# A chunked state-space scan on one core: the product of C with the carried state as three fp32r products of split halves

**Profiler page.** The page is one execution under the profiler, slowest core; times in us unless marked ns, Lnnn a source line. Parts: engine busy times, 40 slices in busy tenths (PEclk is TensorE's granted clock), DMA queues, the critical chain, the costliest instruction groups (busy, mean ns, idle before and its releaser), DMA issues. The chain is left out here.

```text
span 2848.9 us, 65132 instructions
## 1 busy us (share of the span) xinstructions
PE 2472.4 (87%) x22029; PEld 1943.5 (68%) x22029; DVE 2229.2 (78%) x4151; ACT 1767.7 (62%) x3188; POOL 1750.2 (61%) x1484
## 2 busy tenths in 40 slices
PE   4507662999999999999999949999999999999997
PEld 3406652777777777777777737777777777777775
DVE  7798523788888888887888758787878788878887
ACT  2300222777677767777777647776777677767775
POOL 3192673566666666666666626665666666656664
PEclk9755796999999999999999969999999999999999
DMA  5500494400000000000000040000000000000001
GB/s 193 206 7 1 148 214 132 78 11 22 12 23 11 23 12 23 11 22 12 23 11 22 10 173 19 15 19 16 18 15 19 16 19 15 18 16 18 15 18 61
DMA packets 98306, 122.27 MB, mean 43 GB/s; under 512 B 13222, under 2 KB 75344, under 8 KB 97104
## 3 DMA queue, kind: packets, MB, share of 16 engines
q1 hardware_dynamic: 81900, 95.51, 10.5%
q0 software_dynamic: 10256, 13.11, 2.8%
q10 hardware_dynamic: 5780, 9.02, 1.1%
HBM read 83.38 MB, written 42.61 MB: 44 GB/s over the span
## 5 line engine op out<-in xcount | busy, mean ns | idle before, releaser
L1206 POOL TENSOR_TENSOR xdec<-xdt,gr 128x512 f32<-128x512 f32 x258 | 269.4, 1044 | 806.7 <-DVE xdt L1396 806.7
L1389 DVE SCALAR_TENSOR_TENSOR conv<-psX,gr,conv 128x256 f32<-128x256 f32 x1560 | 666.2, 477 | 69.5 <-ACT conv L1283 65.3
L1299 ACT ACTIVATE psSeg<-psSeg 128x512 f32<-128x512 f32 x520 | 302.7, 582 | 483.6 <-PE psSeg L1532 480.3
L1559 PEld LDWEIGHTS psYd<-xdt,dec 128*64 128x64 f32 x8192 | 260.3, 138 | 184.9 <-issue 184.9
L1403 DVE TENSOR_TENSOR dec<-psSeg,CBT_e 128x512 f32<-128x512 f32 x520 | 355.2, 683 | 21.7 <-ACT psSeg L1299 20.9
L1444 DVE TENSOR_TENSOR acc<-acc,psSO 128x256 f32<-128x256 f32 x258 | 108.3, 420 | 307.1 <-PE psSO L1594 307.1
L1223 POOL TENSOR_TENSOR y<-y,zs 128x512 f32<-128x512 f32 x256 | 329.3, 1286 | 20.1
L1220 POOL TENSOR_TENSOR y<-y,xt 128x512 f32<-128x512 f32 x256 | 330.7, 1292 | 0.0
L1559 PE MATMUL psYd<-xdt,dec 128*64 128x64 f32 x8192 | 295.8, 225 | 0.0
L1283 ACT ACTIVATE conv<-psX,gr 128x256 f32<-128x256 f32 x520 | 277.8, 562 | 25.9 <-PE psX L1509 16.8
L1509 PE MATMUL psX<-xn_hi,wx_hi 128*128 128x260 f32 x1048 | 224.7, 296 | 66.6 <-issue 65.3
(11 more groups left out here) (245 smaller groups left out, 5796.7 us busy)
## 6 DMA issues: line engine op xcount, KB each, us to landing
wgu<-in_L_ffn_w_gate_up SPq DMA_DIRECT2D x32, 256.0 KB, 3.0
wst<-in_L_attn_W_in ACTq DMA_DIRECT2D x16, 512.0 KB, 3.7
wst<-in_L_attn_W_out SPq DMA_DIRECT2D x16, 512.0 KB, 3.8
wst<-in_L_attn_W_in SPq DMA_DIRECT2D x16, 512.0 KB, 3.7
gr<-grp_dram SPq DMA_DIRECT2D x18, 272.0 KB, 2.8
grp_dram<-grp SPq DMA_DIRECT2D x1, 4352.0 KB, 14.7
odd_dram<-zrow SPq DMA_DIRECT2D x1, 4224.0 KB, 26.3
segL<-acs_dram SPq DMA_DIRECT2D x264, 12.0 KB
```

The costliest lines, as they stand in the source:

```text
L1206: nc.gpsimd.tensor_tensor(xdec[n % 2][:, :, :], xdt[n % 2][:, :, :], per_head(n, 2), ALU.mult).then_inc(xdec_ok, 1)
L1299: nc.scalar.activation(psSeg[:, :, :], psSeg[:, :, :], ACT.Exp).then_inc(exp_ok, 1)
L1389: nc.vector.scalar_tensor_tensor(cacc[q % 2][:, j, :], x_bank(G, q, j)[:, k:k + SEG], const(q, j, k), cacc[q % 2][:, j, :], ALU.mult, ALU. ...
L1559: mm = nc.tensor.matmul(psYd[t0:t0 + P // 2, h, :], dec[(n // SG) % 2][:, n % SG, h, t0:t0 + P // 2], xdt[n % 2][:, h, :], start=True, sto ...
```

**Timings so far.**

- median of 3 runs: 2850.44 us (2849.47 to 2851.28)
- the profiled execution: 2850.96 us, span 2848.9 us
- TensorE (PE) busy: 2472.4 us, 87% of the span
- VectorE (DVE) busy: 2229.2 us, 78%
- ScalarE (ACT) busy: 1767.7 us, 62%
- GpSimd (POOL) busy: 1750.2 us, 61%
- 590 to 1420 us of the span: PE, DVE, ACT, POOL busy: 807.60, 685.93, 601.07, 544.28 us of 830
- granted clock there: 1.00

**Reference program.**

```python
zxbcdt = hidden_states @ W_in
z, xBC, dt = jnp.split(zxbcdt, [INTER, 2 * INTER + 2 * N], axis=-1)
xBC = silu(causal_conv4(xBC) + conv_b)
x, Bt, Ct = jnp.split(xBC, [INTER, INTER + N], axis=-1)
...
Y_diag = jnp.einsum('bcln,bcsn,bhcls,bcshp->bclhp', Cc, Bc, Lmat, xdt)
states = jnp.einsum('bcln,bhcl,bclhp->bchpn', Bc, decay_states, xdt)
...
new_states = jnp.einsum('bhzc,bchpn->bzhpn', decay_chunk, states)
states_in = new_states[:, :-1]
Y_off = jnp.einsum('bcln,bchpn,bhcl->bclhp', Cc, states_in, state_decay)
y = Y_diag + Y_off + x * D
yf = y * silu(z)
yf = yf * rsqrt(mean(yf * yf) + EPS) * norm_weight
return yf @ W_out
```

**Patch.** C and S get a high half (rounded to fp32r) and a low half (the rest). C is staged through the tiles of S and xt and split once for each sequence, in `change`. S is split in every step but a group's last: ScalarE copies the high half (`state_high`, last in its step but for weight work), GpSimd subtracts for the low half, between its two operations on y. `from_state` waits for the low half and runs three fp32r products, high-high, high-low and low-high, where it ran one f32 product. The halves of S are single tiles, so a split also waits until the product of the step has read them.

```diff
@@ -916,7 +916,7 @@
         hi_lo = lambda name, shape: (sb(name + "_hi", shape, F32R), sb(name + "_lo", shape, F32R))
 
         xn = hi_lo("xn", [P, KT, KC - 1 + L + 1])
-        CT = sb("CT_e", [P, L])
+        CT = hi_lo("CT_e", [P, L])
         Btok, CBT = sb("Btok_e", [P, NC, NS]), sb("CBT_e", [P, NC, P])
         acc = sb("acc", [P, NC, HID])
 
@@ -931,6 +931,7 @@
         xt = two("xt", [P, GH, HD])
         xdt, xdec = two("xdt", [P, GH, HD]), two("xdec", [P, GH, HD])
         S = two("S", [P, GH, HD])
+        Sp = hi_lo("Sp", [P, GH * HD])
         Sd = sb("Sd", [P, GH, HD])
         y = two("y", [P, GH, HD])
         yT = hi_lo("yT", [P, GT, P])
@@ -966,16 +967,17 @@
     NQ, TQ = 4, L // 4
     CQ = NC // NQ
     stage = [a.rearrange("p (k t) -> p k t", k=KT) for a in (flat(xs[0]), flat(xs[1]), flat(zs[0]), flat(zs[1]))]
+    ct_stage = [flat(a) for a in v["S"] + v["xt"]]
     res = [dec[q // 2][:, q % 2, :, :].rearrange("p h l -> p (h l)").rearrange("p (c d) -> p c d", d=HID) for q in range(NQ)]
     halves = [v["wst"][:, 0:512], v["wst"][:, 512:], flat(v["xdt"][0]), flat(v["xdt"][1]), flat(v["xdec"][0]), flat(v["xdec"][1])]
     w_parts = [[w[p][:, k, :] for p in (hi, lo)] for w in (wx, wz) for k in range(KT)]
     rows = lambda a, q: a[(b - 1) * L + q * TQ:(b - 1) * L + (q + 1) * TQ, :].rearrange("(c p) d -> p c d", p=P)
     with ExitStack() as cx:
         ve, rt, r0, r1 = (cx.enter_context(nc.sbuf_tensor(f"f_{n}{b}", [P, NC], F32)) for n in ("ve", "rt", "r0", "r1"))
-        r_in, xn_in = ([s(f"{n}{q}") for q in range(NQ)] for n in ("r_in", "xn_in"))
+        r_in, xn_in, ct_in = ([s(f"{n}{q}") for q in range(NQ)] for n in ("r_in", "xn_in", "ct_in"))
         w_in = [s(f"w0_in{i}") for i in range(len(halves))]
-        g0_in, w_hi, w_lo, xn_hi, xn_lo, f_chain, f_sqrt, f_done, cleared = (s(n) for n in (
-            "g0_in", "w_hi", "w_lo", "xn_hi", "xn_lo", "f_chain", "f_sqrt", "f_done", "cleared"))
+        g0_in, w_hi, w_lo, ct_hi, xn_hi, xn_lo, f_chain, f_sqrt, f_done, cleared = (s(n) for n in (
+            "g0_in", "w_hi", "w_lo", "ct_hi", "xn_hi", "xn_lo", "f_chain", "f_sqrt", "f_done", "cleared"))
         with nc.Block() as block:
             @block.sync
             def _(sp):
@@ -986,6 +988,8 @@
                 if begins:
                     for q in range(NQ):
                         sp.dma_start(stage[q], v["xn_dram"][b][:, :, q * TQ:(q + 1) * TQ]).then_inc(xn_in[q], 16)
+                    for q in range(NQ):
+                        sp.dma_start(ct_stage[q], v["ct_dram"][b][:, q * TQ:(q + 1) * TQ]).then_inc(ct_in[q], 16)
                     for i in range(2 * KT):
                         c0, k = (INTER, 0)[i // KT], i % KT
                         sp.dma_start(halves[i], W_in[k * P:(k + 1) * P, c0:c0 + GC]).then_inc(w_in[i], 16)
@@ -993,7 +997,6 @@
                     for i in range(2):
                         sp.dma_start(halves[2 * KT + i].rearrange("p (t n) -> p t n", n=HID),
                                      W_out[i * 2 * P:(i + 1) * 2 * P, :].rearrange("(t p) n -> p t n", p=P)).then_inc(w_in[2 * KT + i], 16)
-                    sp.dma_start(CT[:, :], v["ct_dram"][b]).then_inc(rest_in, 16)
                     sp.dma_start(Btok[:, :, :], v["btok_dram"][b]).then_inc(rest_in, 16)
                     sp.dma_start(CBT[:, :, :], v["cbt_dram"][b]).then_inc(rest_in, 16)
                 if ends:
@@ -1029,6 +1032,9 @@
                     for i in range(2 * KT):
                         act.wait_ge(w_in[i], 16)
                         nc.scalar.copy(w_parts[i][hi], halves[i]).then_inc(w_hi, 1)
+                    for q in range(NQ):
+                        act.wait_ge(ct_in[q], 16)
+                        nc.scalar.copy(CT[hi][:, q * TQ:(q + 1) * TQ], ct_stage[q]).then_inc(ct_hi, 1)
                     act.wait_ge(g0_in, 16)
                     for t in range(GT):
                         if t % 2 == 0:
@@ -1065,6 +1071,9 @@
                         dve.wait_ge(xn_hi, q + 1)
                         c0 = KC - 1 + q * TQ
                         nc.vector.tensor_tensor(xn[1][:, :, c0:c0 + TQ], stage[q], xn[0][:, :, c0:c0 + TQ], ALU.subtract).then_inc(xn_lo, 1)
+                    for q in range(NQ):
+                        dve.wait_ge(ct_hi, q + 1)
+                        nc.vector.tensor_tensor(CT[lo][:, q * TQ:(q + 1) * TQ], ct_stage[q], CT[hi][:, q * TQ:(q + 1) * TQ], ALU.subtract).then_inc(xn_lo, 1)
                     for t in range(GT):
                         dve.wait_ge(w_hi, 2 * KT + t + 1)
                         nc.vector.scalar_tensor_tensor(wo[lo][:, t, :], out_w(t), norm_w(t), wo[hi][:, t, :], ALU.mult, ALU.subtract).then_inc(xn_lo, 1)
@@ -1072,9 +1081,9 @@
 
 def scan(nc, sem, v, sq):
 
-    (ident, ssq, xn, CT, Btok, CBT, acc, wx, wz, wo, wst, gr, segR, segL, cacc, xs, zs, dec, xt, xdt, xdec, S, Sd, y, yT, junk, flat,
+    (ident, ssq, xn, CT, Btok, CBT, acc, wx, wz, wo, wst, gr, segR, segL, cacc, xs, zs, dec, xt, xdt, xdec, S, Sp, Sd, y, yT, junk, flat,
      psX, psZ, psT, psSO, psSeg, psYo, psYd, STEPS, TURNS, SEGS, HH, TU, CREDIT, OUT_DONE) = (v[n] for n in (
-         "ident ssq xn CT Btok CBT acc wx wz wo wst gr segR segL cacc xs zs dec xt xdt xdec S Sd y yT junk flat "
+         "ident ssq xn CT Btok CBT acc wx wz wo wst gr segR segL cacc xs zs dec xt xdt xdec S Sp Sd y yT junk flat "
          "psX psZ psT psSO psSeg psYo psYd STEPS TURNS SEGS HH TU CREDIT OUT_DONE").split())
     grp_dram, acs_dram, W_in, W_out, o_out, rest_in = (v[n] for n in ("grp_dram", "acs_dram", "W_in", "W_out", "o_out", "rest_in"))
     hi, lo = 0, 1
@@ -1083,11 +1092,11 @@
     s = lambda n: sem(f"e{sq}_{n}")
     x_mm, z_mm, seg_mm, xt_mm, yo_mm, yd_mm, st_mm, yt_mm, op_mm = pe_sems = [s(n) for n in (
         "x_mm", "z_mm", "seg_mm", "xt_mm", "yo_mm", "yd_mm", "st_mm", "yt_mm", "op_mm")]
-    tap0, x_ok, z_ok, exp_ok, xt_ok, yth_ok, sq_ok, wh_ok = act_sems = [s(n) for n in (
-        "tap0", "x_ok", "z_ok", "exp_ok", "xt_ok", "yth_ok", "sq_ok", "wh_ok")]
+    tap0, x_ok, z_ok, exp_ok, xt_ok, yth_ok, sq_ok, wh_ok, sh_ok = act_sems = [s(n) for n in (
+        "tap0", "x_ok", "z_ok", "exp_ok", "xt_ok", "yth_ok", "sq_ok", "wh_ok", "sh_ok")]
     tap, conv, xdt_ok, m_ok, u_ok, v_ok, s_ok, acc_ok, ytl_ok, wol_ok = dve_sems = [s(n) for n in (
         "tap", "conv", "xdt_ok", "m_ok", "u_ok", "v_ok", "s_ok", "acc_ok", "ytl_ok", "wol_ok")]
-    xdec_ok, sd_ok, xD_ok, v2_ok, yf_ok, wl_ok = pool_sems = [s(n) for n in ("xdec_ok", "sd_ok", "xD_ok", "v2_ok", "yf_ok", "wl_ok")]
+    xdec_ok, sd_ok, sl_ok, xD_ok, v2_ok, yf_ok, wl_ok = pool_sems = [s(n) for n in ("xdec_ok", "sd_ok", "sl_ok", "xD_ok", "v2_ok", "yf_ok", "wl_ok")]
     acc_zero = s("acc_zero")
     wst_k = wst[:, :].rearrange("p (k n) -> p k n", k=KT)
     w_in = s("w_in")
@@ -1218,6 +1227,10 @@
                 need(pool, v_ok, at(G, n) + 1)
                 need(pool, xD_ok, at(G, n) + 1)
                 nc.gpsimd.tensor_tensor(y[n % 2][:, :, :], y[n % 2][:, :, :], xt[n % 2][:, :, :], ALU.add).then_inc(v2_ok, 1)
+                if chunk(n) < NC - 1:
+                    need(pool, sh_ok, n_st(G, n))
+                    need(pool, yo_mm, n_yo(G, n))
+                    nc.gpsimd.tensor_tensor(Sp[lo][:, :], flat(S[(n + 1) % 2]), Sp[hi][:, :], ALU.subtract).then_inc(sl_ok, 1)
                 need(pool, v2_ok, at(G, n) + 1)
                 need(pool, z_ok, at(G, n) + 1)
                 nc.gpsimd.tensor_tensor(flat(y[n % 2]), flat(y[n % 2]), zs[(n // SG) % 2][:, n % SG, :], ALU.mult).then_inc(yf_ok, 1)
@@ -1316,6 +1329,13 @@
                 need(act, sq_ok, at(G, n))
                 col = at(G, n) + (sq * (NG + 1) + 1) * NC - 1
                 nc.scalar.activation(junk[:, :], flat(y[(n + 1) % 2]), ACT.Square, accum_out=ssq[:, bass.ds(col, 1)]).then_inc(sq_ok, 1)
+
+            def state_high(G, n):
+
+                if chunk(n) < NC - 1:
+                    need(act, s_ok, n_st(G, n))
+                    need(act, yo_mm, n_yo(G, n))
+                    nc.scalar.copy(Sp[hi][:, :], flat(S[(n + 1) % 2])).then_inc(sh_ok, 1)
 
             def step(G, n):
                 for u in range(2):
@@ -1341,6 +1361,7 @@
                     silu_x(G, n + 4)
                     y_high(G, n)
                     silu_z(G, n + 2)
+                state_high(G, n)
                 if chunk(n) == 0:
                     load_z(group(G, n) + 1)
                 for i in range(2):
@@ -1480,7 +1501,7 @@
                     tap_k(0, q, k)
             x_dt(0, 0)
             dve.wait_ge(acc_zero, 1)
-            dve.wait_ge(rest_in, 48 * (sq + 1))
+            dve.wait_ge(rest_in, 32 * (sq + 1))
             for n in range(SG):
                 for j in range(2):
                     weigh(0, n, j)
@@ -1545,9 +1566,11 @@
             def from_state(G, n):
                 if chunk(n) == 0:
                     return
-                need(pe, s_ok, n_st(G, n - 1))
+                need(pe, sl_ok, n_st(G, n - 1))
```

(6 more changed lines are left out.)

**Outcome.** New time over old: 1.0245, so slower.

The kernel got slower: 2920.39 us median (2917.53 to 2922.48) against 2850.23 us, a ratio of 1.0245 with a 95% interval of 1.0227 to 1.0263, so 70 us more.

The account below looks back on a forecast made before the run. TensorE was taken to bound the scan. A two-step loop through the low half was to add about 43 us, less give-back in first chunks, plus taps and staging: 30 us in sum, 2880 us, 8 in 10 between 2810 and 2925.

Parts of the forecast that it names:

- the copy on ScalarE may push the taps a little further: ScalarE's copy of S's high half was to delay the convolution's first terms slightly; no size was given.
- The wait for the low half: TensorE, ahead of C times S, was to wait about 0.4 us or more for GpSimd's subtraction, ready at 1518.91.
- a loop over two steps: C times S through VectorE, GpSimd and the low half: 17.66 us against 17.32, about 43 us over 128 pairs.
- 0.2 us for handovers: Allowance for passing work between engines within the two-step loop, about 0.2 us of its 17.66.
- The saving of 0.22 us in each step: Three fp32r products at 0.73 us replace TensorE's f32 product of C and S at 0.95; 53 us over 240 steps.
- TensorE bounds the kernel: In the scan TensorE is busy almost without a gap, so it was taken as the limit where the change acts.
- The starts of the sequences: Staging C, done once for each sequence, was to cost a few us.
- Its rival, 2797 us with the split hidden: Idle GpSimd and VectorE move forward as TensorE shortens, keeping the 53 us saving; chance of faster 0.25.

**Why the prediction was wrong.**

It had the direction (slower) and the measured 2920 us lies within its range of 2810 to 2925, but it forecast 30 us more where 70 were measured, and named the wrong cause. That the direction came out was luck in the main: the wait that it was to follow from is worth about 2 us net of the cheaper product, and the main cause was a term that had no price in its sum.

**The main cause: the place of ScalarE's copy.** The kernel before with nothing but that copy added, read by nobody, took 2901.83 us, 52 us more than the kernel before; with the copy of the odd steps moved behind the two first taps of the next step, in a kernel that has the three products, the time was 2851.51 us, ratio 1.0005 to the kernel before (0.9995 to 1.0014). Taps are the terms of the convolution: in each step ScalarE makes the first term for two tiles, called first and second tap here, and VectorE adds the others. The copy of an odd step runs between the last silu(z) and the first tap of the even step. From the first tap on ScalarE is a row without a gap (tap, table load of 1.28 us, exp, second tap), VectorE waits for the second tap and is then busy up to the new S, and TensorE's output product waits for that S: 0.62 us of copy become 0.59 of the first tap, 0.56 of the second, 0.41 of S and 0.33 of the even step. Where a ScalarE copy for the next group's weights stands in the same stretch, the even step loses more: 0.82 us in chunk 4. The prediction saw this as "the copy on ScalarE may push the taps a little further", without a price.

The Trainium skill, "ScalarE: Activation LUTs", What ACT_TABLE_LOAD costs, gives a table load as 1283 ns and a drain of some 1380 ns more. The trace agrees with the first and not with the second: in the kernel before a load starts at 1507.85, right behind the tap, and the exp at 1509.17, 0.04 us after the load's end. The measurement decides.

**The wait for the low half.** The prediction said that GpSimd's subtraction would end after TensorE needs it, and that the wait would close a loop over two steps and lengthen it by 0.34 us, 43 us in all. The first part is right: TensorE waits 0.5 us longer in an odd step. The loop is not: in the kernel with all of the change the odd steps such as chunk 3 take 8.70 us against 8.66, since TensorE had been waiting for ScalarE's copy of x a little later in the same step, ahead of the transposes of y. Here are these weight loads in chunk 3, in the kernel before, in the kernel after, and with the three products but no split of S:

```profile
1521.83 0.42 PEld L1575 LDWEIGHTS psT<-ident,y 128*128 128x128 f32 x4 [0.90 <-ACT xt L1305]
...
1554.53 0.48 PEld L1598 LDWEIGHTS psT<-ident,y 128*128 128x128 f32 x4 [0.55 <-ACT xt L1318]
...
1529.73 0.42 PEld L1593 LDWEIGHTS psT<-ident,y 128*128 128x128 f32 x4 [1.06 <-ACT xt L1314]
```

The 0.5 us is taken up by 0.35 us less of that wait and by the 0.17 us that the product saves. The loop of the prediction, 17.66 us for two steps that took 17.32, counted the 0.35 us as work; without them it is 17.31, an estimate from these lines, and no longer than the two steps. Its 0.2 us for handovers had no row behind it either: the weight load of the product starts 0.06 us after the low half ends. With the copy left out and the subtraction and its wait kept, two plain steps (chunks 6 and 7) took 17.40 us against 17.37.

With the whole split in place but a product that doesn't wait for it, the time was 2918.54 us against the 2920.39 of the change, so the wait is worth about 2 us net of the cheaper product, no more than the noise. The subtraction itself costs little beside the copy: leaving it out, with the copy kept, gave back 12 us (2908.68 against 2920.39), in chunks 1, 4 and 12 above all, the last two of which come behind GpSimd's own weight work. With the copy left out and the subtraction kept the time was 2881.16 us, 39 us less than with both.

**The saving of 0.22 us in each step.** It was 0.17 in the product. But the step that failed is the one behind it, that TensorE bounds the kernel, so that what is taken off TensorE comes off the time. With the three products and no split of S at all, the kernel took 2853.9 us, no faster than before, with 0.17 us less on TensorE in each of 240 steps (41 us); the staging of C, 7 us, is in that time, so the products gained some 3 us, by the difference. In odd steps TensorE then waits that much longer for ScalarE's copy of x (1.06 us in the last line above, against 0.90); in plain even ones 0.12 us is kept, in chunks 4, 8 and 10, with weight work, none. A TensorE that shows 97% busy (807.60 of 830 us) had neighbours with as little slack as itself.

**The starts of the sequences.** Called a few us; the loads and the splitting of C cost 4.7 and 2.1 us, 7 in sum.

**The sum.** Taken one after the other, the copy is 52 us, staging C 7, and the subtraction beside the copy about 12, which makes 71; measured were 70. In this order the products are near zero. The parts overlap, and another order shares them out otherwise: left out of the whole change, the copy gives back 39 us and not 52. The prediction had 43 for the wait on GpSimd, took it down to 30, and had no term for the copy. Its rival, 2797 us with the split hidden, was further off: even with no split the products gain next to nothing.

**What to carry to other kernels.**

In this kernel a short operation on an engine with idle time was priced by what stands behind it in that engine's order, and not by the engine's busy share: look for the next operation whose consumer has no slack, and put the new one behind it. Before a saving on the busiest engine is counted, ask of each kind of step which wait ends next to it; with three engines in step, 0.17 us less on one of them was given back to the next wait at once.

**What the runs showed of the hardware that was not expected.**

Three fp32r products of 512 columns in a row cost 0.89 us with their weight loads, not three times the 0.23 us of one pass, and the f32 product of the same operands 1.06 us: at this size a split in three passes saves 0.17 us, a sixth.
